# Expert result product in five matmuls: 128 hidden units in three, 48 in two with stacked rows

### What does this kernel compute?

```python
x = x + xattn(layernorm(x), ctx, pos, Wq, Wkv, Wout, bout)
z = layernorm(x)                       # 4096 tokens, D = 256
topk_s, topk_i = top_k(z @ Wg.T, 2)    # E = 8 experts
w = softmax(topk_s), placed at topk_i
for e in range(E):                     # H = 176
    h = silu(z @ W1[e].T) * (z @ W2[e].T)
    y = y + w[..., e:e + 1] * (h @ W3[e].T)
out = x + y
```

### What does the change do?

The result product becomes five matmuls. Units 0 to 127 take three, as before. The other 48 take two: hi by lo in 48 rows, and one in 112 rows that stacks hi (rows 0 to 47) and lo (rows 64 to 111) of the hidden units against two copies of the hi weights; rows 48 to 63 are zero on both sides. The copies and splits of weights and of hidden units become two instructions each. GpSimd sets zeros in the weights at the start and, behind the third weights, copies the hi weights to rows 64 to 111 and sets zeros in the hidden tile; before, it filled two areas of 16 rows with zeros there.

```diff
--- before.py
+++ after.py
@@ -85,9 +85,9 @@
     GW = GH * HD
     TR = 4
     SCALE = float(np.float32(1.0) / np.sqrt(np.float32(HD)))
-    HA = 96
-    HB = H - HA
-    OVER = HA - HB
+    HB = H - P
+    H2 = 64
+    HK = H2 + HB
     RC = TOKENS + P
     NBLK = 2 * TOKENS // P + E - 1
     SPARE = E - 1
@@ -186,7 +186,7 @@
         w12b = sb("w12b", [H - P, E, D])
         w12_hi = sb("w12_hi", [P, E, KC, 2 * H], FR)
         w3_raw = sb("w3_raw", [P, KC, E, H])
-        w3_hi = sb("w3_hi", [HA, E, 2, D], FR)
+        w3_hi = sb("w3_hi", [P, E, 2, D], FR)
 
         cntf = sb("cntf", [1, E])
         nblk = sb("nblk", [1, E])
@@ -232,11 +232,12 @@
         rope_b, rot = mid[:, 3072:3584], mid[:, 3584:4096]
 
         w12_lo = sb("w12_lo", [P, E, KC, 2 * H], FR)
-        w3_lo = sb("w3_lo", [HA, E, 2, D], FR)
+        w3_lo = sb("w3_lo", [P, E, 2, D], FR)
         x_hi = sb("x_hi", [P, 2, D], FR)
         x_lo = sb("x_lo", [P, 2, D], FR)
-        h_hi = sb("h_hi", [HA, 2, 2, P], FR)
-        h_lo = sb("h_lo", [HA, 2, 2, P], FR)
+        h_hi = sb("h_hi", [P, 2, P], FR)
+        h_lo = sb("h_lo", [P, 2, P], FR)
+        h_rest = sb("h_rest", [P, 2, P], FR)
 
 
         wqk_in = sem("wqk_in")
@@ -320,10 +321,10 @@
             kind, e, c = weight_bank(n)
             ps = wt_banks[n % 4]
             if kind == 3:
-                return (w3_hi[:, e].rearrange("p c d -> p (c d)"), w3_lo[:, e].rearrange("p c d -> p (c d)"),
-                        ps[0:HA, 0:2 * D])
+                return [(w3_hi[:, e, 0, :], w3_lo[:, e, 0, :], ps[:, 0:D]),
+                        (w3_hi[0:HB, e, 1, :], w3_lo[0:HB, e, 1, :], ps[0:HB, D:2 * D])]
             first = 0 if kind == 1 else H
-            return w12_hi[:, e, c, first:first + H], w12_lo[:, e, c, first:first + H], ps[:, 0:H]
+            return [(w12_hi[:, e, c, first:first + H], w12_lo[:, e, c, first:first + H], ps[:, 0:H])]
 
         def is_first(t, ahead):
 
@@ -573,6 +574,9 @@
                         xs[:, t.slot(TR), k, :], None).then_inc(scattered[t.slot(TR)], 16)
 
             pool.wait_ge(dve_const, N_DVE_CONST)
+            pool.wait_ge(pool_const, N_POOL_CONST)
+            nc.gpsimd.memset(w3_hi[32:H2, :, 1, :].bitcast(F32), 0.0).then_inc(w3_zero, 1)
+            pool.wait_ge(w3_zero, 1)
 
             def body(do, t):
                 if t.plus(4).within(T) or t.plus(-2).within(T):
@@ -602,8 +606,11 @@
 
 
             pool.wait_ge(wt_sb, E * KC + E)
-            for w3 in (w3_hi, w3_lo):
-                nc.gpsimd.memset(w3[0:OVER, :, 1, :].bitcast(F32), 0.0).then_inc(w3_zero, 1)
+            nc.gpsimd.tensor_copy(w3_hi[H2:HK, :, 1, :].bitcast(F32), w3_hi[0:HB, :, 1, :].bitcast(F32))\
+                .then_inc(w3_zero, 1)
+            pool.wait_ge(w3_zero, 2)
+            nc.gpsimd.memset(h_rest[32:H2].bitcast(F32), 0.0).then_inc(w3_zero, 1)
+            pool.wait_ge(w3_zero, 3)
 
             def ffn_body(do, b):
                 do(take_dest, b)
@@ -806,8 +813,9 @@
                     if n == 0:
                         dve.wait_ge(pv_done, 2 * T)
                     dve.wait_ge(wt_hi, n + 1)
-                    hi, lo, ps = weight_copy(n)
-                    V.tensor_tensor(lo, ps, hi.bitcast(F32), ALU.subtract).then_inc(wt_sb, 1)
+                    for hi, lo, ps in weight_copy(n):
+                        ins = V.tensor_tensor(lo, ps, hi.bitcast(F32), ALU.subtract)
+                    ins.then_inc(wt_sb, 1)
 
 
             def body(do, t):
@@ -880,8 +888,9 @@
 
             def split_hT(b):
                 dve.wait_ge(hT_hi, b.n + 1)
-                V.tensor_tensor(h_lo[:, b.par].rearrange("p c t -> p (c t)"), ps_hT[b.par][0:HA, 0:2 * P],
-                                h_hi[:, b.par].rearrange("p c t -> p (c t)").bitcast(F32), ALU.subtract).then_inc(hT_sb, 1)
+                V.tensor_tensor(h_lo[:, b.par], ps_hT[b.par][:, 0:P], h_hi[:, b.par].bitcast(F32), ALU.subtract)
+                V.tensor_tensor(h_rest[H2:HK, b.par], ps_hT[b.par][0:HB, P:2 * P], h_rest[0:HB, b.par].bitcast(F32),
+                                ALU.subtract).then_inc(hT_sb, 1)
 
             def split_xbT(b):
                 dve.wait_ge(bT_hi, b.n + 1)
@@ -996,8 +1005,9 @@
 
                 for n in which:
                     act.wait_ge(wt_done, n + 1)
-                    hi, _, ps = weight_copy(n)
-                    S.activation(hi, ps, ACT.Copy).then_inc(wt_hi, 1)
+                    for hi, _, ps in weight_copy(n):
+                        ins = S.activation(hi, ps, ACT.Copy)
+                    ins.then_inc(wt_hi, 1)
 
             def sines():
                 act.wait_ge(rope_tables, 1)
@@ -1056,8 +1066,8 @@
             def copy_hT(b):
                 act.wait_ge(hT_done, b.n + 1)
                 wait_past(act, y_done, b.n - 1)
-                S.activation(h_hi[:, b.par].rearrange("p c t -> p (c t)"), ps_hT[b.par][0:HA, 0:2 * P], ACT.Copy)\
-                    .then_inc(hT_hi, 1)
+                S.activation(h_hi[:, b.par], ps_hT[b.par][:, 0:P], ACT.Copy)
+                S.activation(h_rest[0:HB, b.par], ps_hT[b.par][0:HB, P:2 * P], ACT.Copy).then_inc(hT_hi, 1)
 
             def silu(b):
                 act.wait_ge(h_done, b.n + 1)
@@ -1233,10 +1243,9 @@
                         pe.wait_ge(wt_sb, n - 3)
                     ps = wt_banks[n % 4]
                     if kind == 3:
-                        for h in range(2):
-                            for d in range(KC):
-                                ins = M.transpose(ps[0:HA, h * D + d * P:h * D + (d + 1) * P],
-                                                  w3_raw[:, d, e, h * HB:h * HB + HA], ident[:])
+                        for d in range(KC):
+                            M.transpose(ps[:, d * P:(d + 1) * P], w3_raw[:, d, e, 0:P], ident[:])
+                            ins = M.transpose(ps[0:HB, D + d * P:D + (d + 1) * P], w3_raw[:, d, e, P:H], ident[:])
                     else:
                         M.transpose(ps[:, 0:P], w12a[:, e, c * P:(c + 1) * P], ident[:])
                         ins = M.transpose(ps[:, P:H], w12b[:, e, c * P:(c + 1) * P], ident[0:H - P, 0:H - P])
@@ -1340,18 +1349,18 @@
             def transpose_hidden(b):
                 pe.wait_ge(gated_done, b.n + 1)
                 wait_past(pe, hT_sb, b.n - 1)
-                for c in range(2):
-                    ins = M.transpose(ps_hT[b.par][0:HA, c * P:(c + 1) * P], gated[:, b.par, c * HB:c * HB + HA], ident[:])
-                ins.then_inc(hT_done, 1)
+                M.transpose(ps_hT[b.par][:, 0:P], gated[:, b.par, 0:P], ident[:])
+                M.transpose(ps_hT[b.par][0:HB, P:2 * P], gated[:, b.par, P:H], ident[:]).then_inc(hT_done, 1)
 
             def result(b):
                 e = expert_of(b)
                 pe.wait_ge(hT_sb, b.n + 1)
                 wait_past(pe, y_copied, b.n - 1)
-                parts = [(h, w, c) for c in range(2) for h, w in ((h_hi, w3_hi), (h_hi, w3_lo), (h_lo, w3_hi))]
-                for n, (h, w, c) in enumerate(parts):
-                    ins = M.matmul(ps_y[b.par][:, 0:D], h[:, b.par, c, :],
-                                   w[:, bass.ds(e, 1), c, :].rearrange("p a d -> p (a d)"),
+                parts = [(h_hi[:, b.par], w3_hi, slice(0, P), 0), (h_hi[:, b.par], w3_lo, slice(0, P), 0),
+                         (h_rest[0:HB, b.par], w3_lo, slice(0, HB), 1), (h_rest[0:HK, b.par], w3_hi, slice(0, HK), 1),
+                         (h_lo[:, b.par], w3_hi, slice(0, P), 0)]
+                for n, (h, w, rows, c) in enumerate(parts):
+                    ins = M.matmul(ps_y[b.par][:, 0:D], h, w[rows, bass.ds(e, 1), c, :].rearrange("p a d -> p (a d)"),
                                    start=(n == 0), stop=(n == len(parts) - 1))
                 ins.then_inc(y_done, 1)
 
@@ -1361,7 +1370,7 @@
 
             last_weights(transpose_weights, transpose_block, first_experts)
             pe.wait_ge(wt_sb, NWT)
-            pe.wait_ge(w3_zero, 2)
+            pe.wait_ge(w3_zero, 3)
 
             def ffn_body(do, b):
                 do(hidden, b)
```

### Where does the old version spend its time?

One profiled execution on the slowest core, in us unless ns is written; L12 is line 12 of the kernel. 1 busy time (PEld: TensorE's weight loads), 2 busy tenths in 40 slices (PEclk: granted clock), 3 DMA queues, 4 the chain that ended last, 5 costly groups with the idle time before them and its releaser, 6 DMA issues.

```text
span 642.7 us, 22369 instructions
## 1 busy us (share of the span) xinstructions
PE 509.0 (79%) x7781; PEld 389.0 (61%) x7782; DVE 453.9 (71%) x1277; ACT 302.6 (47%) x778; POOL 314.4 (49%) x532
## 2 busy tenths in 40 slices
PE   3789888888888888788887878759999999899300
PEld 2556565555655556565565544528999999889200
DVE  5558987878878788787887765655555565565386
ACT  3357565665656656566564643434333343333000
POOL 5534656465564655646565452402555555455300
PEclk9979999999999999999999997658999999999755
DMA  4100323131121210211111010442333333332498
GB/s 96 29 25 18 110 57 84 56 99 49 41 78 40 73 39 33 61 32 60 35 33 38 20 40 31 123 115 77 112 110 122 112 107 112 101 110 74 137 367 305
DMA packets 53190, 54.01 MB, mean 84 GB/s; under 512 B 10853, under 2 KB 48879, under 8 KB 53104
## 3 DMA queue, kind: packets, MB, share of 16 engines
q1 hardware_dynamic: 41696, 31.29, 17.0%
q0 software_dynamic: 6480, 16.82, 6.9%
q10 hardware_dynamic: 4928, 4.72, 2.2%
HBM read 29.31 MB, written 23.90 MB: 83 GB/s over the span
## 4 chain that ended last, share of the span: by engine, by line
PE 55%; DVE 18%; issue 12%; another core or an unknown queue 6%; DMA 5%; POOL 1%; ACT 1%; SPq 1%; DVEq 0%; POOLq 0%
PE logit_banks L1335 11%; PE logit_banks L1353 7%; DVE negmax L664 7%; PE bank L1205 5%; PE logit_banks L1165 5%; PE qkv_banks L1112 4%; PE logit_banks L1173 4%; DVE mid L644 4%; DMA mid<-result_rows 3%; PE qkv_banks L1123 3%; PE bank L1134 2%; PE bank L1313 2%; PE qkv_banks L1104 2%; PE qkv_banks L1344 2%
## 5 line engine op out<-in xcount | busy, mean ns | idle before, releaser
L562 POOL TENSOR_TENSOR mid<-mid,mask 128x512 f32<-128x512 f32 x64 | 65.3, 1042 | 129.3 <-ACT mid L958 129.3
L598 POOL DMA_INDIRECT result_rows<-w12a,blk_dest x71 | 69.6, 980 | 89.2 <-DVE w12a L893 43.3
L664 DVE TENSOR_REDUCE negmax<-logit_banks 128x16 f32<-128x1024 f32 x64 | 75.4, 1219 | 41.4 <-remote 41.0
L1192 PE MATMUL bank<-late 128*32 128x64 f32 x2048 | 60.6, 222 | 25.7 <-issue 24.2
L977 ACT ACTIVATE late<-logit_banks 128x1024 f32<-128x1024 f32 x64 | 65.5, 1025 | 22.5 <-PE logit_banks L1173 21.8
L571 POOL DMA_INDIRECT routed_rows<-xs,slots x64 | 66.0, 1031 | 19.2 <-issue 16.4
L1192 PEld LDWEIGHTS bank<-late 128*32 128x32 f32 x2048 | 45.0, 109 | 46.7 <-issue 45.1
L878 DVE TENSOR_TENSOR gated<-act_h,logit_banks 128x176 f32<-128x176 f32 x71 | 24.0, 338 | 65.8 <-ACT act_h L1065 61.4
L1065 ACT ACTIVATE act_h<-logit_banks 128x176 f32<-128x176 f32 x71 | 22.5, 318 | 98.7 <-PE logit_banks L1335 93.0
L671 DVE RECIPROCAL rden<-bank 128x256 f32<-128x256 f32 x32 | 56.1, 1752 | 3.7 <-PE bank L1198 3.7
L972 ACT ACTIVATE mT<-bank 32x128 f32<-32x128 f32 x32 | 8.5, 267 | 105.6 <-PE bank L1155 105.6
(11 more groups left out here) (172 smaller groups left out, 1323.8 us busy)
## 6 DMA issues: line engine op xcount, KB each, us to landing
xb<-routed_rows SPq DMA_DIRECT2D x71, 128.5 KB, 2.1
mid<-result_rows SPq DMA_DIRECT2D x32, 256.0 KB, 4.9
x_sb<-in_x_dram SPq DMA_DIRECT2D x32, 128.0 KB
out_dram<-late ACTq DMA_DIRECT2D x16, 256.0 KB, 4.8
ctx_sb<-in_ctx_dram SPq DMA_DIRECT2D x32, 64.0 KB
mid<-mT SPq DMA_DIRECT2D x128, 4.0 KB
w12a<-in_L_ffn_W_dram SPq DMA_DIRECT2D x2, 1024.0 KB, 5.7
routed_rows<-pad_row SPq DMA_DIRECT2D x11, 128.5 KB, 4.3
```

What stands on the lines that cost most here:

```text
L562: nc.gpsimd.tensor_tensor(km[:, c], kqT[:, t.par, KC + c].rearrange("p (b k) -> p b k", b=2).unsqueeze(2).broadcast_to([P, 2, GH, N]), mas ...
L598: nc.gpsimd.indirect_dma_start(results[:, :], bass.IndirectOffsetOnAxis(ap=blk_dest[:, b.slot(RB):b.slot(RB) + 1], axis=0), y_sb[:, b.slot ...
L664: V.tensor_reduce(negmax[:, t.par, 16 * half:16 * half + 16], ps_s[:, 1024 * half:1024 * half + 1024].rearrange("p (h k) -> p h k", k=N), ...
L1192: M.matmul(ps_nd[32 * j:32 * j + 32, c * P + 64 * b:c * P + 64 * b + 64], vst[:, t.par, 16 * b + 4 * r + 2 * y + q, :], probs[:, r, b, 2 * ...
```

### What were the times without the change?

| | |
|---|---|
| median of 3 runs | 645.82 us (644.8 to 649.99) |
| profiled execution, own time | 644.49 us |
| its span in the profile | 642.7 us |
| PE busy | 509.0 us (79%), 7781 instructions |
| DVE busy | 453.9 us (71%) |
| ACT busy | 302.6 us (47%) |
| POOL busy | 314.4 us (49%) |
| result products (L1353), 3 groups of 142 | 46.0, 39.8, 39.8 us busy |
| transposes of gated units (L1344), 142 | 27.1 us busy |

### What was predicted before the run?

TensorE was taken to bound the expert stage: 8.5 us off for removed products, less 0.3 (last blocks), 0.3 (third weights) and 0.5 (routing-table hold), gave 645.8 - 7.4 = 638.4 us, within 635.0 to 643.5.

### Did it help?

The kernel now needs 2.3% more time.

The change made the kernel slower: 661.03 us (median of 10 runs, 658.02 to 667.7) against 645.8 us before; the ratio is 1.0229, with a 95% interval of 1.0189 to 1.0269, so it is clearly slower, though the interval doesn't settle whether by more than 2%. The forecast was 638.4 us.

What follows compares the result with a forecast made beforehand.

Steps and rivals of the forecast that it cites:

- sets the pace of the expert stage: Expert stage, steady stretch: TensorE busy 38.12 of 40 us, against 24.00 for VectorE and 15.65 for ScalarE.
- one of six products: Expert stage on TensorE: one result product fewer in each of 71 blocks, 0.12 us each, 8.5 us off.
- the way to the other side: Expert stage: row-count changes expose weight loads, 0.07 us at each of three, giving 653 us; slower by over 1%: chance 0.08.
- Splitting the copies: Transposed hidden units, ScalarE and VectorE: 0.15 us more per block on each; only the last blocks pay, about 0.3 us.
- the slack: Within a block, between the split's end and the products reading it: 1.2 us, said to take the added copy time.
- Splitting the copies of the third weights: Preparing the third weights: two instructions per bank on both engines, transposes unchanged in number, 0.3 us added.
- The zero fill at the start: Kernel start, GpSimd: said to fall where GpSimd waits for inputs anyway, so given no cost.
- GpSimd's copy of 2048 columns: In front of the routing tables: may hold VectorE longer than the old 1.72 us; 0.5 us, between -1.5 and +1.5.
- the forecast gain of 7.4 us: Whole kernel, net: 8.5 - 0.3 - 0.3 - 0.5 = 7.4 us off 645.8 us.

### Why was the prediction wrong?

**What bounds the stage.** The prediction said TensorE sets the pace of the expert stage and that the other engines have room. That was right for the steady turns: after the change VectorE is busy 26.3 and ScalarE 14.7 of 40 us, and a block's length is the sum of the distances between TensorE's starts. It does not hold for the turn in which the loop jumps, as said below.

**What one product is worth.** The prediction took 0.12 us a block, 8.5 us in all, for one of six products. That was right in mechanism and nearly in size: with the sixth product of the kernel before simply left out, a block went from 2.13 to 2.00 us and the kernel to 635.86 from 643.53 us, 7.7 us less, ratio 0.9857 (0.9787 to 0.9927).

**The step that failed.** The sum held no term for the change of row counts from one matmul to the next. The prediction named it only as the way to the other side, at 0.07 us for each of three changes, a total of 653 us, and gave slower by over 1% a chance of 0.08. There are two such changes in a block that cost, not three, and they cost 0.19 us each. This is the main cause of the measured time: the product of 48 rows stands between products of 128 and 112 rows, and both its own weight load and the one behind it start only together with their matmuls, 0.33 and 0.31 us behind the load before, where a hidden load starts 0.10 to 0.12 us behind. That adds 0.38 us a block where 0.12 to 0.13 were saved. The net is 0.25 us a block and 16.1 us in the stage. With that one product read over 96 rows, zeros in the added ones, the block fell from 2.38 to 2.00 us and the kernel took 644.75 us; over 64 rows, measured beside it, the block stayed at 2.38 us and the kernel at 661.4 us. The kernel before with one of its products cut from 96 to 48 rows rose from 643.5 to 660.2 us, its block by 0.38 us. With the 48-row product cut into two halves side by side the kernel took 666.9 us, with a product of 128 rows between the halves 685.2 us.

The Trainium skill, "TensorEngine Tiling (Array Packing)", under "Key Properties" says that changing the tiling mode drains TensorE, and its "When to Use Tiling" gives a contraction of 64 two row tiles. The runs fit both: 64 rows pay and 96 do not, and two products of 48 rows side by side pay only at their outer edges. The traces show when loads start; they do not record a mode, so that the mode is the reason is argued.

**What was seen ahead and could have warned.** The trace before held expert-stage products of 96 and 128 rows side by side at no cost, and these are of the same class. It also held matmuls of 48 rows between taller ones, in the transposes of the weights, at a granted clock of 0.50 (1.2 GHz). Each load there starts together with its matmul, the same sign as in the kernel after:

```profile
398.58 0.18 PEld L1242 LDWEIGHTS logit_banks<-ident,w12b 48*128 48x128 f32 x1 [0.23 <-issue]
398.58 0.34 PE L1242 MATMUL logit_banks<-ident,w12b 48*128 48x48 f32 x1
398.85 0.18 PEld L1241 LDWEIGHTS logit_banks<-ident,w12a 128*128 128x128 f32 x1
398.85 0.47 PE L1241 MATMUL logit_banks<-ident,w12a 128*128 128x128 f32 x1
...
399.25 0.18 PEld L1242 LDWEIGHTS logit_banks<-ident,w12b 48*128 48x128 f32 x1 [0.22 <-issue]
```

A pair takes 0.67 us. Behind them, at the same clock, four transposes of 128 rows take 0.85 us, by the distance between the copies of ScalarE that wait for them, so two take 0.43. As an estimate from these rows, the two changes cost about 0.24 us there. Shapes differ, so it is rough, and at full clock the cost was 0.38 us; but 0.24 us is already twice the 0.12 us to be saved, and would have put the forecast on the slower side.

**Beside the path.** Splitting the copies cost ScalarE 0.28 + 0.26 for 0.38 us and VectorE 0.29 + 0.28 for 0.42 us, 0.15 us each as estimated, and within a block the slack took it. Splitting the copies of the third weights was given 0.3 us: from their first transpose to the first routing-table instruction it took 7.8 us before and 7.6 after. The zero fill at the start delayed the first normalised tile by 0.4 us, and a wait for weights right behind it absorbed that. The prediction gave GpSimd's copy of 2048 columns 0.5 us; VectorE's tables were instead finished 1.3 us sooner after they began (6.5 against 7.8 us), as there is one hold of 1.88 us where there were two of 1.78 and 1.72. Of that only 0.2 us reached the start of the stage.

**What the sum overlooked.** Even without the changes of height, the forecast gain of 7.4 us was not reached: the kernel with its 48-row product read over 96 rows took 644.75 us where the kernel before, measured beside it, took 648.2 us, a gain of 3.5 us, ratio 0.9923 (0.9881 to 0.9965). Once in eight blocks the engines jump back in their loops, and TensorE waits. Relative to the other turns, this turn is 1.12 us longer before and 1.70 us longer there: 8 x 0.58 = 4.6 us of 9.2 given back. The forecast had no term for it. Another 0.9 us went because TensorE stayed at 1.2 GHz for 5.3 and not 3.3 us at the start of the stage; that is chance as far as these runs show, as the kernel before with its sixth product left out, whose code is that of before up to there, stayed so for about 6 us.

Part of the longer turn comes from the shorter block and part, it seems, from the split copies. With the copies in one part the turn with the jump is longer than the others by 1.36 us at 2.00 us a block (the sixth product left out), 1.12 at 2.13 (before) and 0.34 at 2.51 (one of the six over 48 rows). With the copies in two parts it is 1.70 at 2.00 (the short product over 96 rows) and 0.93 at 2.38 (the change itself), where a straight line through the former gives about 0.6. So at the same length of block the two-part kernels lose about 0.3 us more at each jump, an estimate of 8 x 0.3 = 2.4 us, although the slack covers the copies in every other turn. No run split the copies alone, so this isn't shown.

### What carries over to other kernels?

Count the height of each matmul (its rows of contraction), not only the matmuls: in a stream of products of 96 to 128 rows at full clock a lone one of 48 or 64 rows cost about 0.38 us here, three times the product that it saved. Pad it with zero rows, which worked here at 96, or put all the short ones side by side. Look in the trace for loads that start together with their matmul. And before shortening an engine's turn, look at the turn in which the loop jumps: part of the gain goes back there.

### What did the runs show of the hardware?

- The cost of a change of height is a step: 128 to 48 to 112 rows, 128 to 64 to 112 and 96 to 48 to 96 each added 0.38 to 0.39 us for the pair of changes; 128 to 96 to 112 added nothing. Between 64 and 96 nothing was run.
- Few columns in the load do not have this cost: the transposes of gated units that load 48 columns start 0.11 us behind their neighbours, and with them the block of five products without a height change takes 2.00 us, as it does with two transposes that load 96 columns.
- The weight load itself hardly depends on its rows: 183 ns at 48 rows, 188 at 96, 186 at 112, 190 to 192 at 128. The Trainium skill, "TensorE: Matmul & The Clock Gate", under "Step-by-step: what each phase is for", says that its time goes by columns and not by rows; these rows agree. What changes is whether it runs behind a matmul.
- The loss doesn't show as idle time. PE counts as busy 38.50 of 40 us with the gaps and 38.12 of 40 in the kernel before, because a matmul whose load is exposed is recorded as longer (380 and 385 ns against 280). The starts of consecutive rows show it, busy shares don't.
- A pause of TensorE at the loop's jump closes as the blocks grow, by about 2 us for each microsecond of block. The turn with the jump was longer than the others by 1.36 us at 2.00 us a block, 1.12 at 2.13 and 0.34 at 2.51 with the copies in one part; and by 1.70 at 2.00, 0.93 at 2.38, 0.91 at 2.44 and 0.25 at 2.77 with the copies in two.
